# Sparse graph attention layer, 2048 nodes: paced loads at the start, row sums taken with the query product, LN2's last operation split between ScalarE and GpSimd, and a reordered tail

## What was changed

- Loads: the key and value weights come in two parts with a semaphore each. Adjacency tiles 5, 6 and 7, w1 and w2 are loaded after the table is written, with two transfers in flight at a time. Tile 8 + j is loaded after item j was weighed. One scan an item in items 0 to 7, two in item 8 (before: two in items 1 and 2, the last in item 7).
- TensorE: ten matmuls of a constant at the start. The row sums of x are a 257th column of the query product. The fold of b2 moves from item 0 to item 1, ahead of its slot sums. The long item's slot sums and projection stand between parts of item 15's second layer.
- LN2's second operation of items 0 to 8: ScalarE multiplies by the root, GpSimd adds the bias row; `half` has two buffers.
- The roots of rounds 9 to 11 go from VectorE (Newton's step after a guess of ScalarE) to GpSimd. The one-hot marks of the long rows go from one VectorE operation to 17 of ScalarE. The long item's exponential stands ahead of item 15's relus. The requests for the long rows and their scan come one item later.

```diff
-POOL_ROOTS = 8
+POOL_ROOTS = 11
+WARM = 10
+POOL_OUTS = 8
-BEHIND = {0: (6,), 1: (7, 8), 2: (9, 10), 3: (11,), 4: (12,), 5: (13,), 6: (14,), 7: (15,)}
+BEHIND = {0: (6,), 1: (7,), 2: (8,), 3: (9,), 4: (10,), 5: (11,), 6: (12,), 7: (13,), 8: (14, 15)}
+AHEAD = 8
...
                 for c in range(PIECES):
                     cols = bass.ts(c, N // PIECES)
-                    sp.dma_start(adj_ring[:, r, cols], adj[bass.ts(t, P), cols]).then_inc(adj_in[r], 16)
+                    if paced and c >= 2:
+                        sp.wait_ge(adj_in[r][c % 2], 16 * (PIECES // 2 * (t // ADJ_RING) + c // 2))
+                    sp.dma_start(adj_ring[:, r, cols], adj[bass.ts(t, P), cols]).then_inc(adj_in[r][c % 2], 16)
...
-            load_adj(5)
             for r in range(TABLE_PARTS):
                 sp.wait_ge(table_written[r], 16 * T // TABLE_PARTS)
-            load_adj(EARLY)
-            sp.wait_ge(gathered[0], 16 * (NBRS - FIRST))
-            sp.dma_start(w1[:], w_1.rearrange("(k p) n -> p k n", p=P)).then_inc(ff_weights_in, 16)
-            sp.dma_start(w2[:], w_2.rearrange("(k p) n -> p k n", p=P)).then_inc(ff_weights_in, 16)
+            load_adj(5, paced=True)
+            load_adj(6, paced=True)
+            for c in range(4):
+                if c >= 2:
+                    sp.wait_ge(w1_in[c % 2], 16 * (c // 2 + 1 - c % 2))
+                sp.dma_start(w1[:, c // 2, bass.ts(c % 2, FF // 2)],
...
+            load_adj(7, paced=True)
+            for c in range(4):
+                if c >= 2:
+                    sp.wait_ge(w2_in[c % 2], 16 * (c // 2))
+                sp.dma_start(w2[:, bass.ts(c, FB // 4)],
...
-            for t in range(EARLY + 1, EARLY + ADJ_RING):
-                load_adj(t)
             for j in range(ITEMS + 3):
-                for t in BEHIND.get(j, ()):
-                    if t + ADJ_RING < T:
-                        load_adj(t + ADJ_RING)
                 if GATH_RING + j < T:
                     load_self(GATH_RING + j)
+                if AHEAD + j < T:
+                    load_adj(AHEAD + j)
                 if 0 <= j - 3 < ITEMS:
                     store_out(j - 3)
...
+            def ln2_shift(p):
+                r = p % OUT_RING
+                wait_alone(pool, out_scaled, p + 1)
+                g.tensor_tensor(outs[:, r], outs[:, r], ln2[:, 1], ALU.add).then_inc(out_ready, 1)
...
                     gather(t, range(FIRST, NBRS))
+                if 0 <= j - 3 <= POOL_OUTS:
+                    ln2_shift(j - 3)
...
+            for n in range(WARM):
+                mm(bank[WO_BANK][:, 0:P], ones[:], ones[:], start=True, stop=True)
...
-                    last = mm(b, xt[:, t, k], wkvq[:, k, 2 * D:3 * D], start=False, stop=k == KD - 1, skip_group_check=True)
-                last.then_inc(q_product, 1)
+                    mm(b, xt[:, t, k], wkvq[:, k, 2 * D:3 * D + 1], start=k == 0, stop=False, skip_group_check=True)
+                mm(b[:, 0:D], ones_bf[0:96, :], bias_parts[:, 0:D], start=False, stop=True, skip_group_check=True).then_inc(q_product, 1)
...
-            for t in range(T):
-                if t % (T // 2) == 0:
-                    pe.wait_ge(x_biased, 1 + t // (T // 2))
-                last = add_row_sum(bank[TURN_BANK + 2][:, t:t + 1], xt[:, t], True)
-            last.then_inc(x_summed, 1)
...
                     for a in range(4):
                         first_layer(p - 1, a)
-                    second_layer(p - 1)
+                    second_layer(p - 1, 0, 4)
                     sum_slots(p)
+                    second_layer(p - 1, 4, 6)
                     project(p)
+                    second_layer(p - 1, 6, FB)
                     turn_norm(p)
                     continue
+                if p == 1:
+                    pe.wait_ge(w1_in[0], 48)
+                    pe.wait_ge(w1_in[1], 32)
+                    fold_b2()
...
-                    pe.wait_ge(ff_weights_in, 80)
-                    fold_b2()
...
+            def ln2_scale(p):
+                r = p % OUT_RING
+                act.wait_ge(half2, p + 1)
+                act.wait_ge(rstd_ready, p + 3)
+                if p >= OUT_RING:
+                    act.wait_ge(stored[r], 16 * stores_of(r, p))
+                af(outs[:, r], half[:, p % 2], ACT.Copy, scale=rstd[:, (p + 3) % 2, 1:2]).then_inc(out_scaled, 1)
...
+            def mark_places():
+                act.wait_ge(place_coded, 1)
+                act.wait_ge(checked, T)
+                for t in range(T):
+                    last = af(place_sq[:, t], col_no[:, 0:P], ACT.Square, bias=place_code[:, t:t + 1])
+                last.then_inc(place_squares, 1)
+                act.wait_ge(place_squares, 1)
+                af(onehot, place_sq, ACT.Relu, bias=ones[:, 0:1], scale=-1.0).then_inc(onehot_ready, 1)
...
                     normalize(j - 1)
+                if 0 <= j - 3 <= POOL_OUTS:
+                    ln2_scale(j - 3)
...
             spread_2(LONG - 2)
+            exponent(LONG)
             for a in range(4):
                 relu(LONG - 1, a)
-            exponent(LONG)
-            spread_2(LONG - 1)
...
-                if j >= 3:
+                if j - 3 > POOL_OUTS:
+                    if j - 4 == POOL_OUTS:
+                        wait_alone(dve, out_ready, j - 3)
                     ln2_out(j - 3)
...
-                v.tensor_tensor(onehot, col_no[:, 0:P].unsqueeze(1).to_broadcast([P, T, P]),
-                                place_code[:].unsqueeze(2).to_broadcast([P, T, P]), ALU.is_equal).then_inc(onehot_ready, 1)
```

More of the change, by code:

```diff
@@ L67, in sem @@
             return ctx.enter_context(nc.semaphore(name))
-        wkvq = sb("wkvq", [P, KD, 3 * D])
+        wkvq = sb("wkvq", [P, KD, 3 * D + 1])
         wo = sb("wo", [P, KD, D + 1])
@@ L96, in build @@
         xt = sb("xt", [P, T, KD, P])
-        q = sb("q", [P, T, D])
+        q = sb("q", [P, T, D + 1])
         adj_ring = sb("adj_ring", [P, ADJ_RING, N + 8], I32)
@@ L118, in build @@
         hid = sb("hid", [P, FB, P])
-        half = sb("half", [P, D])
+        half = sb("half", [P, 2, D])
         outs = sb("outs", [P, OUT_RING, D])
@@ L130, in build @@
         x_mean = sb("x_mean", [P, T])
+        bo_mean = sb("bo_mean", [P, 1])
         sum2 = sb("sum2", [P, 1])
@@ L158, in build @@
         onehot = adj_ring[:, 1, 0:N // 2].bitcast(F16).rearrange("p (t n) -> p t n", t=T)
+        place_sq = adj_ring[:, 4, 0:N // 2].bitcast(BF16).rearrange("p (t n) -> p t n", t=T)
         long_gath = [adj_ring[:, 2 * a:2 * a + 2].rearrange("p r n -> p (r n)")[:, 0:SLOTS * 2 * D].bitcast(F32)
@@ L195, in build @@
         wts = bank[WTS_BANK][:, 0:WIDE * H].rearrange("p (s h) -> p s h", h=H)
-        kv_weights_in = sem("kv_weights_in")
+        kv_weights_in = [sem(f"kv_weights_in{k}") for k in range(KD)]
         q_weights_in = sem("q_weights_in")
@@ L202, in build @@
         wo_in = sem("wo_in")
-        ff_weights_in = sem("ff_weights_in")
+        w1_in = [sem(f"w1_in{c}") for c in range(2)]
+        w2_in = [sem(f"w2_in{c}") for c in range(2)]
         xt_in = [sem(f"xt_in{i}") for i in range(len(XT_GROUPS))]
-        adj_in = [sem(f"adj_in{i}") for i in range(ADJ_RING)]
+        adj_in = [[sem(f"adj_in{i}_{c}") for c in range(2)] for i in range(ADJ_RING)]
         table_written = [sem(f"table_written{i}") for i in range(TABLE_PARTS)]
@@ L214, in build @@
         long_stored = sem("long_stored")
+        ones_ready = sem("ones_ready")
         bias_zeroed = sem("bias_zeroed")
@@ L251, in build @@
         wo_sums_ready = sem("wo_sums_ready")
-        x_summed = sem("x_summed")
+        bo_summed = sem("bo_summed")
+        bo_mean_ready = sem("bo_mean_ready")
         x_mean_ready = sem("x_mean_ready")
@@ L275, in build @@
         half2 = sem("half2")
+        out_scaled = sem("out_scaled")
         out_ready = sem("out_ready")
@@ L282, in build @@
         places_copied = sem("places_copied")
+        place_coded = sem("place_coded")
+        place_squares = sem("place_squares")
         onehot_ready = sem("onehot_ready")
@@ L343, in _, with load_adj @@
             rows = w_kvq.rearrange("(k p) n -> p k n", p=P)
-            sp.dma_start(wkvq[:, :, 0:2 * D], rows[:, :, 0:2 * D]).then_inc(kv_weights_in, 16)
-            def load_adj(t):
+            for k in range(KD):
+                sp.dma_start(wkvq[:, k, 0:2 * D], rows[:, k, 0:2 * D]).then_inc(kv_weights_in[k], 16)
+            def load_adj(t, paced=False):
                 r = t % ADJ_RING
@@ L427, in _ @@
             g = nc.gpsimd
+            g.memset(ones[:], 1.0).then_inc(ones_ready, 1)
             g.memset(b_raw, 0.0).then_inc(bias_zeroed, 1)
@@ L431, in _ @@
             g.memset(minus_half[:], -0.5).then_inc(pool_consts, 1)
-            g.memset(ones[:], 1.0).then_inc(pool_consts, 1)
+            g.memset(wkvq[:, :, 3 * D], -1.0 / D).then_inc(pool_consts, 1)
             g.memset(ones_bf[:], 1.0).then_inc(pool_consts, 1)
@@ L443, in _ @@
             pool.wait_ge(pool_consts, 12)
```

(103 more changed lines are left out.)

11 lines of the change are left out of this document (4 added, 7 removed).

## The program it belongs to

```python
mask = adj.astype(f32) + eye(n)                       # x [2048, 256], adj [2048, 2048] int32
q, k, v = (h @ Wq.T + bq), (h @ Wk.T + bk), (h @ Wv.T + bv)          # 8 heads of 32
scores = einsum('hnm', q, k) / sqrt(32);  scores[mask == 0] = -1e9
ctx = softmax(scores) @ v
h1 = layer_norm(h + ctx @ Wo.T + bo) * ln1_g + ln1_b
ff = relu(h1 @ W1.T + b1) @ W2.T + b2                 # 1024 hidden
out = layer_norm(h1 + ff) * ln2_g + ln2_b
```

## Baseline

| | before |
|---|---|
| median of 3 runs (lowest, highest) | 295.61 us (293.75, 296.31) |
| profiled execution: its time, its span | 294.42 us, 292.7 us |
| busy: PE, DVE, ACT, POOL | 88%, 77%, 56%, 52% of the span |
| products (L1143) start, items 1, 2, 3 | 65.66, 79.96, 92.91 us |
| the same, items 4, 5, 6, 7, 8 | 104.49, 115.95, 127.41, 138.88, 150.34 us |
| the same, items 9, 10 | 161.22, 173.29 us |
| slot sums (L617) start, four items in a row | 218.48, 229.19, 240.60, 262.83 us |
| granted TensorE clock, 50-60, 60-70, 70-80 us | 0.74, 0.50, 0.50 |
| the same, 80-95, 95-260, 260-275, 275-292.7 us | 0.93, 1.00, 0.83, 0.69 |
| DMA busy share, 60-80, 80-95, 95-110, 110-125 us | 1.05, 0.93, 0.86, 0.41 |
| GpSimd's gathers in a row start every | 1.3 us (1.0 busy, 0.3 issue) |

### One profiled run, no edit

How to read it: one execution, slowest core, us unless ns; L and a number is a source line. 1 busy time by engine, 2 the same in 40 slices (tenths; PEclk the granted TensorE clock), 3 DMA queues, 4 the chain that set the end, 5 groups by cost and what they waited for, 6 DMA issues and landing times.

```text
span 292.7 us, 4776 instructions
## 1 busy us (share of the span) xinstructions
PE 256.4 (88%) x1548; PEld 220.8 (75%) x1548; DVE 226.4 (77%) x318; ACT 163.1 (56%) x474; POOL 151.0 (52%) x170
## 2 busy tenths in 40 slices
PE   1999999999598998988989999999679999958680
PEld 1444478999397897977979998999669999947570
DVE  0796927849899999999999999998999969380301
ACT  1052536631579788769676747756277577531341
POOL 6400027777675866766767766777777710000001
PEclk9999999755589999999999999999999999997686
DMA  7999965799998972543634634656555110000100
GB/s 230 342 399 407 370 236 194 254 361 375 384 355 294 315 222 74 159 129 88 175 108 119 182 92 121 173 172 216 162 137 150 43 32 20 1 0 20 37 2 16
DMA packets 31192, 52.45 MB, mean 179 GB/s; under 512 B 6905, under 2 KB 12797, under 8 KB 31051
## 3 DMA queue, kind: packets, MB, share of 16 engines
q1 hardware_dynamic: 17960, 27.54, 28.1%
q0 software_dynamic: 10480, 19.86, 22.7%
q10 hardware_dynamic: 2726, 4.73, 4.3%
HBM read 60.70 MB, written 6.42 MB: 229 GB/s over the span
## 4 chain that ended last, share of the span: by engine, by line
DVE 41%; PE 23%; issue 14%; DMA 11%; SPq 6%; ACT 3%; POOL 1%; POOLq 0%; DVEq 0%
PE psum L635 9%; DVE idx L1072 9%; DMA adj_ring<-in_adj_dram 9%; DVE sc L1154 8%; DVE prod L1143 8%; PE psum L648 6%; PE psum L617 5%; SPq L353 4%; DVE pv L1199 3%; PE psum L625 2%; DVE half L1208 1%; DVE outs L1234 1%; DVE gath L1065 1%; DMA gath<-kv_table,idx 1%; DVE psum L1190 1%
## 5 line engine op out<-in xcount | busy, mean ns | idle before, releaser
L457 POOL DMA_INDIRECT gath<-kv_table,idx x112 | 115.8, 1034 | 70.6 <-issue 55.5
L635 PE MATMUL psum<-h_t,w 128*128 128x128 f32 x544 | 70.1, 283 | 1.6 <-ACT h_t L935 1.6
L635 PEld LDWEIGHTS psum<-h_t,w 128*128 128x128 f32 x544 | 67.7, 199 | 3.0 <-ACT h_t L935 1.6
L648 PE MATMUL psum<-w,hid 128*128 128x256 f32 x272 | 61.8, 380 | 3.7 <-ACT hid L867 3.6
L648 PEld LDWEIGHTS psum<-w,hid 128*128 128x128 f32 x272 | 50.3, 190 | 10.4 <-ACT hid L867 4.2
L617 PE MATMUL psum<-eye,pv 128*128 128x128 f32 x288 | 39.0, 295 | 10.2 <-DVE pv L1199 10.2
L617 PEld LDWEIGHTS psum<-eye,pv 128*128 128x128 f32 x288 | 35.9, 154 | 12.7 <-issue 12.7
L867 ACT ACTIVATE hid<-psum,b_fold 128x128 f32<-128x128 f32 x136 | 38.7, 368 | 11.5 <-PE psum L635 11.1
L825 ACT ACTIVATE squares<-adj_ring,minus_half 128x2048 f16<-128x2048 int32 x16 | 32.0, 1997 | 23.1 <-DVE gath L1065 17.7
L1154 DVE TENSOR_REDUCE sc<-prod 128x64 f32<-128x2048 f32 x17 | 38.9, 2286 | 0.6
L1199 DVE TENSOR_TENSOR pv<-gath,psum 128x2048 f32<-128x2048 f32 x16 | 36.6, 2287 | 1.5
(11 more groups left out here) (142 smaller groups left out, 296.2 us busy)
## 6 DMA issues: line engine op xcount, KB each, us to landing
adj_ring<-in_adj_dram SPq DMA_DIRECT2D x64, 256.0 KB, 9.3
kv_table<-gath ACTq DMA_DIRECT2D x16, 256.0 KB, 5.6
gath<-kv_table SPq DMA_DIRECT2D x13, 256.0 KB, 3.0
w<-in_w_dram SPq DMA_DIRECT2D x2, 1024.0 KB, 7.2
out_dram<-outs SPq DMA_DIRECT2D x16, 128.0 KB, 2.9
gath<-kv_table,idx POOLq DMA_INDIRECT x112, 3.6
xt<-in_x_t_dram SPq DMA_DIRECT2D x3, 512.0 KB, 9.7
wkvq<-in_w_kvq_dram SPq DMA_DIRECT2D x1, 512.0 KB, 4.8
```

The lines of the kernel that those rows point to most:

```text
L457: pool.indirect_dma_start(dst, None, table, bass.IndirectOffsetOnAxis(ap=ids, axis=0), bounds_check=N - 1, oob_is_err=False).then_inc(done ...
L635: last = mm(bank[FF1_BANK + f // HALF_FB][:, bass.ts(f % HALF_FB, P)], w1[:, k, bass.ts(f, P)], h1_t[:, k], start=f % HALF_FB == 0 and k = ...
L648: last = mm(dst, hid[:, f], w2[:, f], start=False, stop=f == FB - 1, skip_group_check=True)
```

## A guess before measuring

VectorE was taken to bound items 4 to 8, at 11.46 us an item. Start-up 3, LN2 3, items 9 to 11 1.5 and tail 3 made 10.5 us, discounted to 9: predicted 286.5 us, range 280.5 to 293.

## Timing with the edit

Run time went up by 2.6%.

The changed kernel took 302.26 us (median of 4 runs, 301.30 to 303.53); the kernel before took 294.68 us in runs of the same kind. Their ratio is 1.026, with a 95% interval of 1.019 to 1.033: slower by about 7.6 us, outside the predicted range and on the other side. The profiled execution took 301.3 us and spans 299.4 us.

The account below looks back on a forecast made before the run.

Parts of the forecast that it names:

- The fold behind the projection: Start-up: moving the b2 fold behind item 0's projection ends ScalarE's 6.9 us wait; item 2's products at about 74, not 79.96.
- Paced loads: Start-up: pacing the loads removes the 4.2 us gather delay of item 1's products, which then start at 63 us.
- The start-up's predicted net gain: Items 0 to 2: row sums removed, fold moved and loads paced together give a net 3 us by item 9.
- LN2's split: Items 3 to 8: VectorE loses LN2's second operation, 0.48 us an item, for about 3 us in all.
- ScalarE gets 17 operations: Item 10: ScalarE's replacement for VectorE's 2.3 us one-hot operation, estimated at 5 to 6 us, gives back some of the gain.
- Items 9 to 11: VectorE loses the roots (0.7 us each) and the 2.3 us one-hot operation until TensorE's 10.6 us binds; net 1.5 us.
- The strongest way to the other side: Body: GpSimd, with shift, roots and gathers queued, takes 12 us an item and binds; with late tile 5, about 300 us.
- The late adjacency tile 5: Start-up, part of the strongest way to the other side: tile 5, now loaded after the table, delays item 0.
- The tail: End: long item's exponential no longer behind four relus, split second layer keeps TensorE busier; 3 us, less if clock stays low.

## Afterwards

### Why the prediction was wrong

The prediction said 286.5 us, 9 us faster than before; the changed kernel is 7.6 us slower. The main cause is where two pieces of moved work stand in their engines' lists. The 17 ScalarE operations that mark the long rows stand in one block of 6.8 us ahead of the copy that TensorE's next layer needs; with the marks given back to VectorE alone, the kernel took 296.94 us instead of 302.26. The fold of b2 (32 matmuls of TensorE), moved behind item 0's turned norm, keeps VectorE waiting for 5.62 us before item 2; with the fold moved one place ahead alone, the kernel took 297.67 us. With both put right it took 292.48 us, 0.9% less than the kernel before. So these two account for 9.8 us, more than the whole loss.

Point by point (the step of an item is the distance between the start of VectorE's product operation in it and in the next):

- **"The fold behind the projection" was to free item 1 and start item 2 at about 74 us.** This step failed, because the fold's new place was misread. The fold went behind item 0's projection, as the prediction said, but also behind its turned norm, and one reader of it was left out: VectorE's b1 minus the fold, at the end of item 1, which has item 2's products behind it. The norm waited for a root that stood among GpSimd's gathers (statistics ready at 71.6 us, root done at 75.8), TensorE idled for 6.03 us, and the fold then ran 6.83 us at 0.50 of the clock. Item 2 started at 84.61 us. With the fold one place ahead it started at 78.08 us, still not at 74: item 1 alone, with its one scan and a wait of 1.55 us for adjacency tile 7, took 12.3 us.
- **Paced loads (two transfers in flight at a time) were taken as a gain only.** In part right: item 1's products started at 64.30 us instead of 65.66, without their 4.2 us wait for a gather. The gain is small beside the scatter: in five other kernels with the same loads they started at 64.6 to 66.3 us. And the limit made adjacency tiles late. In the changed kernel the 3.83 us of waiting for tile 7 were hidden behind the fold; with the marks and the fold put right, tiles 7 and 8 cost 1.58 and 2.69 us, and items 1 and 2 gave back only 1.0 us for the two scans that item 8 took over at 4.7 us or more. Without the limit these two waits were gone. The start-up's predicted net gain of 3 us by item 9 was a loss of 5.9, or of 7.7 without the 1.8 that LN2's split saved on the way.
- **"ScalarE gets 17 operations, estimated at 5 to 6 us, which gives some of that back."** This step failed too. The size was too small by 0.8 us or more (6.8 us); what counted is the step from it to the price. It was set off as a part of the 2.3 us that VectorE saves, and nothing was said of who stands behind it in ScalarE's list. Items 9 to 11 were to gain 1.5 us and lost 6.5. Item 11's step went from 9.7 us to 17.9: the block, then TensorE at a lower clock. The granted clock was 0.77 over 185 to 200 us, and 1.00 there with the marks on VectorE. As to the rule behind it, the Trainium skill, page "PSUM — Partial Sum Buffer", section "Engine vs sequencer instructions", calls the queues of ScalarE, VectorE and GpSimd strict FIFO; the trace agrees, as the copy of h1 began 5.1 us after TensorE had turned the norm and directly behind the block.
- **The larger part of the block was the number of its operations.** The 16 squares of 128 columns took 4.78 us in a row, 0.30 us each (one by itself lasts 0.39 and overlaps the next), and the one operation over the same 2048 columns took 2.00 us. The Trainium skill, page "VectorE: DVE Perf Modes", section "The TRN2 errata — SBUF-src ops pay a fixed extra latency per instruction", gives ScalarE 224 cycles plus one per column at 1.2 GHz for an SBUF source; for 128 columns that makes an estimate of 0.29 us, and the trace agrees with its 0.30.
- **LN2's split (its second operation from VectorE to ScalarE and GpSimd) was to give 3 us.** The mechanism was right and the term too large: VectorE's steps went from 11.46 to 11.10 us, 0.36 each and not 0.48, which makes 1.8 us over the five steps of items 3 to 7. With the split undone the kernel took 303.63 us, 1.4 more, which is within the measurement.
- **The strongest way to the other side, GpSimd as the bound at 12 us an item, did not come about.** Its addition took 0.74 us, inside the estimate of 0.5 to 1, and steps of 11.1 us show that it kept up. The late adjacency tile 5 named beside it was real and small: VectorE waited 3.32 us for it, and the second part of item 0's products started 2.8 us later. The kernel did end on that other side, but by two causes that the prediction did not price.
- **The tail (the long item's exponential ahead of item 15's relus, item 15's second layer divided around the long item's sums and projection) was to give 3 us and gave 5.1 to 6.7.** With the old tail put back, the kernel took 308.91 us; by the traces the tail is 6.4 us shorter. The mechanism was right and the term too small: VectorE's wait for the long item's exponential fell from 5.37 to 1.50 us, TensorE's gap before the long item's slot sums from 3.42 to 1.28 us, the sums took 3.68 us instead of 5.03, and the first layer behind them 5.26 instead of 6.33, at a higher clock (granted 0.89 and 0.87 in the two halves of the last 29 us, 0.78 and 0.71 in those of the last 31 with the old tail).

What stays open: whether the pacing is worth its waits. Without the limit, marks and fold put right, the kernel took 290.68 us (ratio to the kernel before 0.981 to 0.997) against 292.48 (0.987 to 0.994): no difference that the runs resolve, since tiles 7 and 8 came in time, but the first gathers came 2.7 us late and VectorE waited 2.30 us for the fold. Tile 5 loaded before the table, as in the kernel before, was not tried with the rest, and neither were the two scans of item 8 in their old places, nor the row sums with the query product, the moved roots and the ten constant matmuls by themselves.

### What to carry to other kernels

When work moves to an engine that is half idle, look at the next instruction in that engine's list and at who waits for it; a block of 6.8 us on a ScalarE that was 56% busy cost 5.3 us of time, because the copy of h1 stood behind it. For each moved producer, list every reader: the fold has one on VectorE, with item 2's products behind it in the list. And where a big change comes out slower, line up the starts of one operation item by item: two steps stood out here, and putting the two right turned a loss of 2.6% into a gain of 0.9%.

### What the runs showed of the hardware

A gap of 3.96 us (190.4 to 194.4 us) in a TensorE that had been busy at a granted 1.00 was followed by a fall: 1.00 until 193 us, 0.50 from 194 to 199, and 1.00 again from 200, after TensorE had been busy since 194.4. In the slow stretch four projection matmuls took 1.92 us instead of 1.03, so that the stall of one engine was partly paid twice. At the start TensorE had only 0.45 us of matmuls between 54.0 and 64.4 us and was granted 1.00 until 56, 0.50 from 57 until 87, and the fold ran within that. The gap and the fall stand together in the trace, and the gap began first both times; the kernel with the marks on VectorE, which has neither between 185 and 200 us, fits that the one leads to the other, but no run changed the gap alone.

```profile
194.00:202.00 8.00, 7.64 (x53) 7.21 (x54) 0.48 (x1) 4.48 (x18) 1.95 (x4) 0.63 0.11 36
```

(Stretch 194 to 202 us of the changed kernel, with the granted clock as the third number from the end.)
